# Gated experts: the product of expert e+1 and the next chunk's pieces ahead of the sum of expert e on VectorE

### Which function is being tuned?

```python
def moe_ff(x, gate_w, w1, w2, w3):
    b, t, d = x.shape
    xf = x.reshape(b * t, d)
    scores = xf @ gate_w
    topk_scores, topk_idx = jax.lax.top_k(scores, TOPK)
    topk_probs = jax.nn.softmax(topk_scores, axis=-1)
    weight = jnp.sum(jax.nn.one_hot(topk_idx, EXPERTS, dtype=xf.dtype) * topk_probs[..., None], axis=1)
    h = jax.nn.silu(jnp.einsum('td,edh->eth', xf, w1)) * jnp.einsum('td,edh->eth', xf, w2)
    out_e = jnp.einsum('eth,ehd->etd', h, w3)
    out = jnp.einsum('etd,te->td', out_e, weight)
    return out.reshape(b, t, d)
```

### Which lines change?

For the gated experts VectorE gets a step of its own, `vector_gated`. The product of expert e+1 is issued ahead of the sum of expert e, with the next chunk's pieces between the two; the first product of a chunk is issued at the end of the chunk before (for the first chunk: ahead of its routing). The routing is cut in two, `vector_pick` and `vector_weigh`, issued at e = 4 and e = 5; for the other two kinds the two halves still follow one another. The split of the input moves from the place between the product and the sum of expert 7 to the place between the product of expert 7 and the sum of expert 6. The other engines' programs are unchanged.

```diff
-    def vector_route(self, dve, order, c):
+    def vector_pick(self, dve, order, c):
...
         order.mark(ins)
+
+    def vector_weigh(self, dve, order, c):
+
+        k, nc, r = self.k, self.k.nc, self.r
         dve.wait_ge(*self.exps(c + 1))
...
         order.wait()
         dve.wait_ge(*self.misc_drained(self.m * (c + 1)))
-        gated = self.kind == "gated"
+        if self.kind == "gated":
+            self.vector_gated(dve, order, c, prepare)
+            return
         for e in range(E):
-            if gated:
-                self.vector_add(dve, order, c, e)
             if prepare and e == E - 1:
                 self.vector_xnt(dve, order, c + 1)
             self.vector_out(dve, order, c, e)
...
                 if e == 4:
-                    self.vector_route(dve, order, c + 1)
-                if e == 7 and not gated:
+                    self.vector_pick(dve, order, c + 1)
+                    self.vector_weigh(dve, order, c + 1)
+                if e == 7:
                     self.vector_bias(dve, order, c + 1)
+
+    def vector_gated(self, dve, order, c, prepare):
+
+
+        for e in range(E):
+            if e < E - 1:
+                self.vector_add(dve, order, c, e + 1)
+            if prepare:
+                if e == 0:
+                    self.vector_stats(dve, order, c + 1)
+                if e == 1:
+                    self.vector_scale(dve, order, c + 1)
+                if e == 4:
+                    self.vector_pick(dve, order, c + 1)
+                if e == 5:
+                    self.vector_weigh(dve, order, c + 1)
+                if e == 6:
+                    self.vector_xnt(dve, order, c + 1)
+            self.vector_out(dve, order, c, e)
+        if prepare:
+            self.vector_add(dve, order, c + 1, 0)
 
     def vector(self, dve, order):
...
         self.vector_xnt(dve, order, 0)
-        self.vector_route(dve, order, 0)
+        if self.kind == "gated":
+            self.vector_add(dve, order, 0, 0)
+        self.vector_pick(dve, order, 0)
+        self.vector_weigh(dve, order, 0)
         if self.kind != "gated":
             self.vector_bias(dve, order, 0)
```

### Where does the old version spend its time?

The page is one execution under the profiler, slowest core; times in us unless marked ns, Lnnn a source line. Parts: engine busy times, 40 slices in busy tenths (PEclk is TensorE's granted clock), DMA queues, the critical chain, the costliest instruction groups (busy, mean ns, idle before and its releaser), DMA issues.

```text
span 2058.8 us, 34342 instructions
## 1 busy us (share of the span) xinstructions
PE 1767.5 (86%) x12026; PEld 1355.8 (66%) x12026; DVE 929.6 (45%) x2428; ACT 885.5 (43%) x1936; POOL 170.3 (8%) x188
## 2 busy tenths in 40 slices
PE   2699997999779999999996999989998499957777
PEld 1588894666556666666665999846665367646666
DVE  3422225555345555555553332245553455544443
ACT  0243442555436766666663444334554155531111
POOL 0200003111000000000002000201110100020000
PEclk9799998999999999999997999979999699979999
DMA  6000001111200000000200000001100000100000
GB/s 220 0 1 1 0 1 34 48 47 34 75 1 4 4 3 0 3 3 3 84 1 24 1 1 0 7 20 32 32 21 20 21 22 22 49 35 1 1 0 21
DMA packets 30265, 46.10 MB, mean 22 GB/s; under 512 B 5044, under 2 KB 25544, under 8 KB 28504
## 3 DMA queue, kind: packets, MB, share of 16 engines
q1 hardware_dynamic: 30168, 44.78, 7.1%
HBM read 30.73 MB, written 1.05 MB: 15 GB/s over the span
## 4 chain that ended last, share of the span: by engine, by line
PE 60%; ACT 14%; DVE 11%; issue 10%; POOL 1%; DMA 0%; DVEq 0%; ACTq 0%; SPq 0%; POOLq 0%
PE probs_ps L638 13%; ACT shared L2062 6%; PE scores L1290 5%; PE scores L626 4%; PE probs_ps L1254 4%; PE probs_ps L1257 4%; PE scores L628 4%; PE scores L627 4%; PE mixed L1270 3%; ACT attn_work L2085 3%; PE scores L1234 3%; PE scores L1236 3%; DVE shared L2008 2%; PE scores L1894 2%; PE misc L1935 2%
## 5 line engine op out<-in xcount | busy, mean ns | idle before, releaser
L638 PEld LDWEIGHTS probs_ps<-w_down,shared 128*128 128x128 f32 x2560 | 311.2, 198 | 19.6 <-issue 5.9
L638 PE MATMUL probs_ps<-w_down,shared 128*128 128x128 f32 x2560 | 313.5, 282 | 10.2 <-DVE shared L787 10.2
L799 DVE SCALAR_TENSOR_TENSOR x<-probs_ps,comb,x 128x128 f32 (+1 forms) x384 | 108.2, 345 | 409.6 <-PE probs_ps L638 409.2
L1466 DVE TENSOR_REDUCE attn_neg_max<-scores 128x4 f32<-128x1024 f32 (+1 forms) x192 | 216.7, 1132 | 137.4 <-PE scores L1236 98.9
L878 ACT ACTIVATE shared<-scores,l_small 128x512 f32<-128x512 f32 x256 | 170.8, 691 | 182.6 <-PE scores L628 181.5
L1599 ACT ACTIVATE shared<-probs_ps 128x512 f32<-128x512 f32 (+1 forms) x384 | 195.4, 560 | 112.7 <-PE probs_ps L1257 109.3
L2062 ACT ACTIVATE shared<-scores,wide_neg_max 128x384 f32<-128x384 f32 x256 | 151.8, 593 | 162.4 <-DVE wide_neg_max L1997 130.1
L626 PE MATMUL scores<-attn_q,attn_k_own 128*128 128x512 f32 x384 | 166.7, 434 | 49.8 <-DVE shared L787 40.0
L1257 PE MATMUL probs_ps<-attn_q,attn_k_own 128*128 128x256 f32 (+1 forms) x768 | 193.5, 363 | 0.0
L1997 DVE TENSOR_REDUCE wide_neg_max<-scores 128x1 f32<-128x384 f32 x256 | 130.7, 552 | 78.3 <-PE scores L1896 78.3
L628 PE MATMUL scores<-attn_q,attn_k_own 128*128 128x512 f32 x384 | 156.5, 408 | 0.0
(11 more groups left out here) (231 smaller groups left out, 2777.6 us busy)
## 6 DMA issues: line engine op xcount, KB each, us to landing
attn_k_own<-attn_work SPq DMA_DIRECT2D x192, 64.0 KB, 2.0
w_up<-in_l_up SPq DMA_DIRECT2D x6, 1024.0 KB, 8.0
w_down<-in_l_down SPq DMA_DIRECT2D x4, 1024.0 KB, 10.9
attn_work<-in_l_mask SPq DMA_DIRECT2D x8, 512.0 KB, 3.9
attn_ctx<-in_ctx_t SPq DMA_DIRECT2D x24, 128.0 KB, 2.4
attn_w<-in_l_w SPq DMA_DIRECT2D x1, 2048.0 KB
xnt<-in_ctx_t SPq DMA_DIRECT2D x1, 1024.0 KB, 5.4
y<-in_l_memory SPq DMA_DIRECT2D x1, 1024.0 KB
```

Source lines behind the costliest of these rows:

```text
L638: ins = nc.tensor.matmul(k.probs_ps[:, e % 2, t * P:(t + 1) * P], k.shared[:, e % 2, f * CW + t * P:f * CW + (t + 1) * P], k.w_down[:, e, ...
L1466: nc.vector.tensor_reduce(self.m.neg_max[:, qt, :, g], scores, AX.X, ALU.max, negate=True).then_inc(self.scores_drained.sem, 1)
```

### How long did it take before?

| | before |
|---|---|
| time, median of 3 runs | 2061.21 us |
| time of the profiled execution | 2060.58 us |
| span in its profile | 2058.8 us |
| busy share PE / PEld / DVE / ACT / POOL | 86% / 66% / 45% / 43% / 8% |
| mean granted TensorE clock | 0.949 |

### What happened to the run time?

Change in run time: -3.2%.

The changed kernel takes 1994.68 us (median of 4 runs, 1993.72 to 1999.83) against 2061.43 us before (median of 4, 2060.78 to 2065.46): ratio 0.968, 95% interval 0.9664 to 0.9696. Predicted were 1995 us in a range of 1987 to 2009.

A forecast was written before the change was run, and what follows sets the result against it. TensorE waits for VectorE's products in the gated stage; without them, 2.6 + 131.7 + 3.4 + 4.0 us from 1843.89 end the last down near 1985.6 instead of 2052.1, 66 us less: 1995 us, range 1987 to 2009.

The forecast's parts named there:

- the next chunk's pieces: VectorE, gated stage: preparation steps such as statistics, scaling, routing, input split; up to about 2 us each, between product and sum.
- An unstalled expert takes 4.54 us: TensorE, gated experts: pace without stalls, 1929.62 - 1925.08 = 4.54 us an expert; 29 experts make 131.7 us.
- the 142 us that the sum counted: TensorE, gated stage: 2.6, 131.7, 3.4 and 4.0 us added from 1843.89, so the last down ends near 1985.6.
- the first resumption: TensorE, gated stage: at 1843.89 it resumes after 8.16 us of waiting; the forecast's count starts there.
- half an up group: TensorE, just after the first resumption: half an up group at the low clock, 2.6 us.
- 29 experts with the preparations among them: TensorE, gated stage: 29 experts at 4.54 = 131.7 us, plus three preparations at 1.35 = 4.0 us.
- the last two down groups: TensorE, end of the gated stage: two more down groups, 3.4 us.
- one preparation: Gated stage: 1.35 us each, counted three times, 4.0 us.
- The first wait moves one expert on and is about half filled: TensorE, first routing: the 8.16 us wait stays but stands one expert later, half of it filled.
- VectorE stays under TensorE's pace: Gated experts: with products at 1.28 us and sums near 1.1 us, VectorE stays under TensorE's 4.54 us an expert.
- The strongest counter-argument: Gated experts: sums wait, VectorE frees down buffers late, TensorE stalls as before; near 2066 us; chance of slower 0.02.
- the earlier split of the next chunk's input: VectorE, end of a chunk: the late xnt split also goes ahead of the last sums; no size given.

### Why was the prediction right?

The main cause of the 66 us: before, VectorE did the product of expert e only after the sum of e-1, and that sum waits for down matmuls which stand in TensorE's own order just ahead of the up matmuls that need the product. So TensorE waited for its own last work to come back through two steps of VectorE, in nearly every expert. With the product issued ahead of the sum, TensorE's waits for it fell from 50.2 us to 3.3 us, and the gated stage from 234.1 to 168.3 us.

In the last chunk of the kernel before: the Silu of expert 1, the down matmuls of expert 0, their sum, the product of expert 1, and the up matmul that waits for it.

```profile
2010.78 1.22 ACT L875 ACTIVATE shared<-scores 128x512 f32<-128x512 f32 x2 [1.52 <-PE scores L628]
...
2012.57 1.95 PE L638 MATMUL probs_ps<-w_down,shared 128*128 128x128 f32 x16
...
2014.56 1.13 DVE L799 SCALAR_TENSOR_TENSOR x<-probs_ps,comb,x 128x128 f32<-128x128 f32 x4 [3.75 <-PE probs_ps L638]
...
2015.51 0.40 PE L628 MATMUL scores<-attn_q,attn_k_own 128*128 128x512 f32 x1
2015.60 1.28 DVE L787 TENSOR_TENSOR shared<-shared,scores 128x512 f32<-128x512 f32 x2
2016.34 0.50 PE L626 MATMUL scores<-attn_q,attn_k_own 128*128 128x512 f32 x1 [0.43 <-DVE shared L787]
2016.67 0.39 PE L627 MATMUL scores<-attn_q,attn_k_own 128*128 128x512 f32 x1
2016.90 0.40 PE L628 MATMUL scores<-attn_q,attn_k_own 128*128 128x512 f32 x1
```

The Silu ended at 2012.00, and the up matmuls of expert 1 stand ahead of the down matmuls of 2012.57; yet its product started only at 2015.60, behind a sum for which VectorE had waited 3.75 us.

The Trainium skill, PSUM — Partial Sum Buffer, section Engine vs sequencer instructions, says that VectorE's queue is strict FIFO and that matmuls run in program order. The traces agree: the product in these rows waited behind a sum with its inputs ready, and with the order of product and sum alone changed TensorE's waits for the product fell from 50.2 to 9.5 us.

- *The product order is the greater part.* With only the order changed, and every piece left behind a sum, the kernel took 2004.26 us (56.5 us gained of 66). With only the pieces moved, it took 2029.92 us (30.8 us): the waits before up matmuls fell from 40.0 to 17.4 us, and none of the 23 went. The two gains overlap: an early product had 2.9 us to spare in an expert of the trace after, and a piece that fits into that delays no product.
- *An unstalled expert takes 4.54 us.* That figure came from an expert of the kernel before whose product was in time; the first and the third chunk have such an expert too, of 4.56 and 4.57 us. Five experts of the last chunk took 22.80 us after, 4.56 us each, at the full clock (1.00, the 2.4 GHz level). This term was 132 of the 142 us that the sum counted from the first resumption to the last down matmul; measured are 1987.50 + 3.73 - 1848.42 = 142.8 us. Term by term: half an up group 2.73 us (forecast 2.6), 29 experts with the preparations among them 1987.50 - 1851.15 = 136.35 us (135.7), the last two down groups 3.73 us (3.4). No row shown beforehand gives the 1.35 us of one preparation; (136.35 - 29 x 4.56) / 3 = 1.37 us bears it out. So it was not luck: no two errors had to cancel.
- *The first wait moves one expert on and is about half filled.* It fell from 8.16 to 3.30 us. The first routing still sets it: with the first product put back behind that routing, in a kernel with the order alone changed, the wait was 8.2 us and the stage 4.6 us longer.
- *VectorE stays under TensorE's pace.* The strongest counter-argument was that each sum now waits for the next product and the pieces, so the down buffers come free late and the time ends near 2066 us (the working of these 5 us above the time before is not given). In the trace after no matmul waits for a sum, and TensorE is busy without a gap where VectorE works 28 us in 40 (the windows below).
- *What had no price.* The prediction named the earlier split of the next chunk's input, but gave it no term of its own. Put back alone it costs 2.8 us of the stage, in three waits of 0.7 us and what follows them. The cut of the routing, with the other pieces ahead of the sums, had no term either and is worth 2.2 us of the stage (173.3 to 171.1 us).
- *What the clock gave.* The sum put the unstalled pace in the place of the stalled one, and so took in the clock without pricing it. TensorE's busy time in the stage fell by 18.6 us for the same matmuls, with the granted clock up from 0.90 to 0.96. About 22 waits fewer at 0.27 us of slow restart each (the last section) make some 6 us of that, an estimate. The other 12 us or so are rows at the lower clock. In the kernel before half an up group behind a wait of 5.01 us took 2.73 us at a clock of 0.50 (the 1.2 GHz level), and behind one of 0.43 us it took 1.49 us at 1.00:

```profile
1881.48:1884.21 2.73, 2.73 (x7) 2.15 (x8) 0.54 (x1) 0.00 (x0) 0.00 (x0) 0.50 0.00 0
2016.34:2017.83 1.49, 1.49 (x6) 1.23 (x7) 0.54 (x1) 0.20 (x1) 0.00 (x0) 1.00 0.00 0
```

Summed over the up and down groups that ran slowly in this way in the kernel before, without the stretch behind the first routing that both kernels have, the excess over their full-clock times is about 12 us, an estimate from the timelines. No run took the clock apart from the waits.

The windows after, from the first chunk's middle to the last chunk's (length, then PE, PEld, DVE, ACT, POOL, and the granted clock):

```profile
1860.00:1900.00 40.00, 40.00 (x253) 35.69 (x253) 28.09 (x90) 10.65 (x18) 2.29 (x3) 1.00 0.00 1
1900.00:1940.00 40.00, 40.00 (x255) 35.77 (x254) 27.77 (x92) 10.24 (x17) 2.29 (x3) 1.00 0.00 0
1940.00:1980.00 40.00, 40.00 (x249) 35.51 (x248) 25.23 (x77) 10.77 (x18) 1.02 (x1) 1.00 0.00 0
```

TensorE is at 40.00 of 40.00 us: in these chunks an order of VectorE's work can give nothing more.

### What carries over to other kernels?

On a queue that runs in order, issue first what the bottleneck engine waits for, and behind it what waits for the bottleneck engine; a loop that closes each expert with its sum puts the two the wrong way round. To forecast such a change, take the pace from one unstalled round in the trace and count rounds; adding up the named waits (50.2 us here) would have missed a quarter of the gain (65.7 us). Small side work gains little from a better place once the product has slack (here, with the order changed and the first product early, the new places of all pieces took the stage from 173.3 to 168.3 us, 5.0 us of 66): look first at how far ahead of its need the product ends.

### What did the runs show of the hardware?

A short wait cost more than its row says. Five experts of the last chunk, before and then after, by the view of windows, both at a granted clock of 1.00:

```profile
2014.28:2040.56 26.28, 24.16 (x143) 19.80 (x142) 11.59 (x30) 5.97 (x10) 0.00 (x0) 1.00 0.00 1
```

```profile
1961.84:1984.64 22.80, 22.80 (x144) 20.20 (x142) 12.52 (x30) 5.99 (x10) 0.00 (x0) 1.00 0.00 1
```

An expert lost (26.28 - 22.80) / 5 = 0.70 us to a wait that is listed with 0.42 to 0.43 us. The other 0.27 us lies in busy time, (24.16 - 22.80) / 5. The rows from 2015.51 to 2016.90, shown with the main cause, tell where: in the stream matmuls start 0.23 us apart (2016.90 - 2016.67), so the last one ahead of the wait, which stands there with its whole 0.40 us, adds 0.17 us, and the first one behind the wait stands 0.33 us ahead of the next, 0.10 us more.

GpSimd slowed VectorE's small steps. The same step of the routing (128 x 4) in the first chunk, beside GpSimd's subtraction on the weights, and in a later chunk without it, timeline of the kernel before:

```profile
1836.92 4.92 POOL L934 TENSOR_TENSOR attn_k_own<-w_up,attn_k_own 128x512 fp32r<-128x512 f32 x4
...
1839.45 1.18 DVE L760 TENSOR_TENSOR route_p<-route_p,route_ex 128x4 f32<-128x4 f32 x1
...
1934.44 0.17 DVE L760 TENSOR_TENSOR route_p<-route_p,route_ex 128x4 f32<-128x4 f32 x1
```

1.18 us against 0.17 us. The Trainium skill, SBUF — State Buffer, section Who interferes with whom, says that a VectorE instruction with two SBUF inputs contends with a GpSimd instruction that reads SBUF, and that the ports which the two share are locked by one at a time; the row agrees, with the step about as long as one of the four GpSimd instructions (4.92 / 4 = 1.23 us). The step lies in the routing behind which the one wait that is left (3.3 us) stands; no run tried to part the two engines there.
